# Reordering the load queue, the start-up and the engine queues of a local cross-attention kernel

### What does this kernel compute?

```python
q = split(rmsnorm(x_tokens, gamma_q) @ Wq.T)      # x_tokens [1, 2048, 256]
kn = rmsnorm(ctx, gamma_kv)                       # ctx [1, 1601, 256]
k = split(kn @ Wk.T)
v = split(kn @ Wv.T)
mask = (jnp.abs(ctx_pos - ctx_index_per_token[:, :, None]) <= 1)[:, None]
scores = jnp.einsum('bhqd,bhkd->bhqk', q, k) / math.sqrt(hd)
w = jnp.where(mask, jnp.square(jax.nn.relu(scores)), 0.0)
denom = jnp.maximum(w.sum(-1, keepdims=True), EPS_DEN)
out = jnp.einsum('bhqk,bhkd->bhqd', w / denom, v)
return x_tokens + out.transpose(0, 2, 1, 3).reshape(B, T, D) @ Wo.T
```

### What was edited?

The context and both gammas come in one load on ScalarE's queue instead of two on two queues, so the key weights' load is the first of SyncE's queue. The value weights' load moves ahead of the first x load and of the last index load, 512 KB each. The index spread is cut in two: the first half stands ahead of the context's sum of squares. Five idle matmuls that do no work for the result (two of 256 columns, two of 128, one of 64) are left out. On TensorE q's first tile goes ahead of the shift of the key rows, and q's second tile ahead of the first pick instead of behind it. The register load of `beyond` is moved forward on ScalarE and TensorE. The queues of ScalarE, VectorE, GpSimd and TensorE for the pairs are ordered anew; the operations in them are the same.

```diff
-            sp.dma_start(gammas_cx_t[:, 1], ctx_t_tiles[:, 1, 0:2 + ROW]).then_inc(in_cx_t[1], 16)
             sp.dma_start(wkv[:, :, 0:D], wkv_t_tiles[:, :, 0:D]).then_inc(in_k, 16)
             sp.dma_start(wq[:], wq_t.rearrange("(p c) n -> p c n", p=P)).then_inc(in_q, 16)
             load_x_t(0)
             load_x_t(1)
             sp.dma_start(index_all[:, FIRST:EARLY], index_row[:, FIRST:EARLY].broadcast_to([P, EARLY - FIRST])).then_inc(in_index, 16)
             load_x_t(2)
+            sp.dma_start(wkv[:, :, D:2 * D], wkv_t_tiles[:, :, D:2 * D]).then_inc(in_v, 16)
             load_x(0)
             sp.dma_start(index_all[:, EARLY:T], index_row[:, EARLY:T].broadcast_to([P, T - EARLY])).then_inc(in_index_rest, 16)
-            sp.dma_start(wkv[:, :, D:2 * D], wkv_t_tiles[:, :, D:2 * D]).then_inc(in_v, 16)
             load_x_t(3)
             load_x(1)
...
-            act.dma_start(gammas_cx_t[:, 0], ctx_t_tiles[:, 0, 0:2 + ROW]).then_inc(in_cx_t[0], 16)
+            act.dma_start(gammas_cx_t[:], ctx_t_tiles[:, :, 0:2 + ROW]).then_inc(in_cx_t, 16)
...
-            for c in range(C):
-                act.wait_ge(in_cx_t[c], 16)
+            act.wait_ge(in_cx_t, 16)
             square_context(cx_t, 0)
             scale_context(cx_g, cx_t)
             row_roots(0)
             act.wait_ge(in_q, 16)
             for c in range(C):
                 nc.scalar.activation(wq[:, c], wq[:, c], ACT.Copy, scale=gq[:, c]).then_inc(wq_ready, 1)
+            act.wait_ge(beyond_ready, 1)
+            is_beyond = act.value_load(beyond[0:1, 0:1], min_val=0, max_val=1)
...
             act.wait_ge(rescale_ready, 1)
             round_rows(0, rescale, k_table, 0)
-            act.wait_ge(index_spread, 1)
+            act.wait_ge(index_spread, 2)
             nc.scalar.activation(second_index, spread[1], ACT.Copy).then_inc(second_index_copied, 1)
-            fill_table(table, 0, k_table, 0, (0, 2))
             act.wait_ge(first_q_ready, 1)
             nc.scalar.activation(q[:, 0, 0], ps_qy[:, 0], ACT.Copy).then_inc(first_q_copied, 1)
-            act.wait_ge(beyond_ready, 1)
-            is_beyond = act.value_load(beyond[0:1, 0:1], min_val=0, max_val=1)
+            fill_table(table, 0, k_table, 0, (0, 2))
+            act.wait_ge(q_ready, 1)
+            nc.scalar.activation(q[:, 0, 1], second_q, ACT.Copy).then_inc(q_copied, 1)
...
-            act.wait_ge(q_ready, 1)
-            nc.scalar.activation(q[:, 0, 1], second_q, ACT.Copy).then_inc(q_copied, 1)
             copy_q(1)
-            squares(0)
             weigh(0)
-            squares(1)
             copy_q(2)
             round_rows(1, rescale, v_table, 0)
             nc.scalar.activation(scaled_v, centre[1], ACT.Copy, scale=rescale[:]).then_inc(scaled_v_ready, 1)
+            squares(0)
             weigh(1)
+            squares(1)
             copy_q(3)
+            fill_table(table, 1, v_table, 0, range(NEIGHBOURS))
             squares(2)
-            fill_table(table, 1, v_table, 0, range(NEIGHBOURS))
             weigh(2)
+            copy_q(4)
             squares(3)
-            copy_q(4)
             squares(4)
+            copy_q(5)
             squares(5)
...
+            dve.wait_ge(key_centred, 1)
+            dve.wait_ge(index_spread, 1)
+            nc.vector.tensor_scalar(onehot[:, 0:PAIR], spread[0], key_off_centre[:, 0:1], None,
+                                    ALU.is_equal).then_inc(onehot_ready, 1)
             dve.wait_ge(beyond_ready, 1)
             is_beyond = dve.value_load(beyond[0:1, 0:1], min_val=0, max_val=1)
             dve.wait_ge(rescale_ready, 1)
             split_rows(0, rescale, k_table, 0)
-            dve.wait_ge(key_centred, 1)
-            dve.wait_ge(index_spread, 1)
-            nc.vector.tensor_scalar(onehot[:, 0:PAIR], spread[0], key_off_centre[:, 0:1], None,
-                                    ALU.is_equal).then_inc(onehot_ready, 1)
...
             sum_heads(0)
             multiply_keys(1)
             sum_heads(1)
+            multiply_keys(2)
             invert_total(0)
-            multiply_keys(2)
             sum_heads(2)
+            multiply_keys(3)
             invert_total(1)
-            multiply_keys(3)
             weigh_pair(0)
+            sum_heads(3)
             invert_total(2)
-            sum_heads(3)
+            multiply_keys(4)
             weigh_pair(1)
-            multiply_keys(4)
+            sum_heads(4)
...
             sum_heads(6)
             weigh_pair(5)
             multiply_keys(7)
+            sum_heads_last(0)
             invert_total(6)
-            sum_heads_last(0)
+            sum_heads_last(1)
+            sum_weights_last(0)
             weigh_late(6, 0)
-            sum_weights_last(0)
-            sum_heads_last(1)
+            sum_weights_last(1)
             invert_last(0)
             weigh_late(6, 1)
-            sum_weights_last(1)
+            invert_last(1)
             weigh_late(7, 0)
-            invert_last(1)
             finish_fifth()
...
+            sum_weights(0)
+            pool.wait_ge(v_table["rounded"], 1)
+            pool.wait_ge(scaled_v_ready, 1)
+            nc.gpsimd.tensor_tensor(rows[:, 1], scaled_v, rows[:, 0].bitcast(F32), ALU.subtract).then_inc(v_table["split"], 1)
             add_eps(0)
-            sum_weights(0)
             bound_total(0)
             pool.wait_ge(in_index_rest, 16)
             spot_keys(EARLY, MIDDLE)
-            pool.wait_ge(v_table["rounded"], 1)
-            pool.wait_ge(scaled_v_ready, 1)
-            nc.gpsimd.tensor_tensor(rows[:, 1], scaled_v, rows[:, 0].bitcast(F32), ALU.subtract).then_inc(v_table["split"], 1)
             add_eps(1)
+            sum_weights(1)
             normalise(0)
-            sum_weights(1)
             bound_total(1)
...
             add_eps(5)
+            sum_third(0)
+            add_eps(6)
+            sum_weights(3)
             normalise(2)
-            sum_third(0)
-            sum_weights(3)
+            bound_total(3)
             sum_two(1)
...
-            def spread_index():
+            def spread_index(pair):
 
                 pe.wait_ge(shift_ready, 2)
                 pe.wait_ge(off_centre_ready, 1)
-                for n in range(FIRST // P):
-                    last = nc.tensor.matmul(spread[n // 2][:, n % 2 * P:(n % 2 + 1) * P],
+                for n in (2 * pair, 2 * pair + 1):
+                    last = nc.tensor.matmul(spread[pair][:, n % 2 * P:(n % 2 + 1) * P],
                                             shift[0:REACH, 0, 0, n:n + 1].to_broadcast([REACH, P]), off_centre[:],
                                             start=True, stop=True)
                 last.then_inc(index_spread, 1)
 
             pe.wait_ge(ones_ready, 1)
             stay_awake(WARM_UPS)
+            spread_index(0)
             sum_context(0)
             pe.wait_ge(reach_part_ready, 1)
             pe.wait_ge(ident_ready, 1)
             nc.tensor.transpose(turned_reach, reach_part[:], ident[0:REACH, 0:REACH]).then_inc(reach_part_turned, 1)
-            stay_awake(2)
-            stay_awake(3, HALF)
+            stay_awake(2, HALF)
             pe.wait_ge(in_k, 16)
             pe.wait_ge(cx_g_ready, C)
             project_rows(cx_g, 0, k_table)
-            spread_index()
-            pe.wait_ge(max_ready, 1)
-            stay_awake(2, P)
-            shift_rows(0, k_table, 0)
+            spread_index(1)
+            pe.wait_ge(beyond_ready, 1)
+            is_beyond = pe.value_load(beyond[0:1, 0:1], min_val=0, max_val=1)
             pe.wait_ge(in_x_t[X_T_OF[0]], 16)
             pe.wait_ge(wq_ready, C)
             project_q_tile(0, 0, ps_qy[:, 0]).then_inc(first_q_ready, 1)
-            pe.wait_ge(beyond_ready, 1)
-            is_beyond = pe.value_load(beyond[0:1, 0:1], min_val=0, max_val=1)
+            shift_rows(0, k_table, 0)
+            project_q_tile(0, 1, second_q).then_inc(q_ready, 1)
 
             with pe.If(is_beyond > 0):
                 pe.wait_ge(in_v, 16)
+                pe.wait_ge(q_copied, 1)
                 with pe.Fori(1, BLOCKS) as b:
 
                     pe.wait_ge(far_added, (b - 1) * (2 * PAIRS) + 1)
...
             pe.wait_ge(onehot_ready, 1)
             pe.wait_ge(second_index_copied, 1)
             pick_tile(ps_k, onehot, table, 0, 0).then_inc(first_k_picked, 1)
-            project_q_tile(0, 1, second_q).then_inc(q_ready, 1)
             pick_second(onehot, table).then_inc(k_picked, 1)
             def turn_late(i):
 
...
             project_q(4)
             pe.wait_ge(v_table["ready"], NEIGHBOURS)
             pick_values(0)
+            project_q(5)
             pick_keys(4)
-            project_q(5)
             pick_values(1)
             project_q(6)
             turn(0)
+            project_q(7)
             pick_values(2)
-            project_q(7)
             pick_keys(5)
             turn(1)
             pick_values(3)
             project_out(0, 7)
+            pick_keys(6)
+            project_out(1, 7)
             turn(2)
```

(78 more changed lines are left out.)

### What does the profiler show before the change?

One profiled execution on the slowest core, in us unless ns is written; L12 is line 12 of the kernel. 1 busy time (PEld: TensorE's weight loads), 2 busy tenths in 40 slices (PEclk: granted clock), 3 DMA queues, 4 the chain that ended last, 5 costly groups with the idle time before them and its releaser, 6 DMA issues.

```text
span 61.0 us, 1029 instructions
## 1 busy us (share of the span) xinstructions
PE 55.4 (91%) x287; PEld 44.6 (73%) x287; DVE 48.9 (80%) x57; ACT 30.7 (50%) x90; POOL 42.2 (69%) x83
## 2 busy tenths in 40 slices
PE   3999999899599999999999999899897999999920
PEld 2755777768288987868988878597785986889800
DVE  3253444999969998999999999999999999882530
ACT  0945643036982999859846561563037056055000
POOL 4700053600599799699998999999998489999000
PEclk9999999999999999999999999999999999999998
DMA  0499799999999820000000000004001304005962
GB/s 0 80 314 296 221 263 321 296 367 391 369 347 355 294 103 11 0 0 0 0 0 0 5 0 11 0 0 172 0 0 41 131 0 172 0 32 195 320 233 86
DMA packets 7254, 8.27 MB, mean 136 GB/s; under 512 B 704, under 2 KB 6096, under 8 KB 7248
## 3 DMA queue, kind: packets, MB, share of 16 engines
q1 hardware_dynamic: 6784, 7.90, 39.7%
q10 hardware_dynamic: 464, 0.31, 1.6%
HBM read 6.11 MB, written 2.10 MB: 135 GB/s over the span
## 4 chain that ended last, share of the span: by engine, by line
PE 32%; issue 21%; DVE 18%; DMA 17%; SPq 8%; DVEq 1%
DMA wkv<-wkv_t 17%; PE ps_qy L1074 6%; DVE prod L652 6%; PE ps_qy L1021 6%; DVE score L668 5%; DVE wv L711 5%; PE ps_k L1074 4%; PE ps_k L999 3%; PE ps_t L1057 3%; SPq L303 3%; PE ps_v L999 3%; PE ps_v L1057 2%; PE ps_t L972 2%; DVE inverse L698 2%; PE ps_v L1074 2%
## 5 line engine op out<-in xcount | busy, mean ns | idle before, releaser
L1021 PE MATMUL ps_qy<-wq,xt 128*128 128x256 f32 x60 | 14.5, 383 | 0.4 <-ACT q L474 0.2
L1021 PEld LDWEIGHTS ps_qy<-wq,xt 128*128 128x128 f32 x60 | 11.1, 189 | 2.6 <-issue 1.2
L652 DVE TENSOR_TENSOR prod<-ps_k,q 128x1536 f32<-128x1536 f32 x7 | 12.2, 1745 | 0.6 <-PE ps_k L999 0.5
L711 DVE TENSOR_TENSOR wv<-ps_v,weight_n 128x1536 f32<-128x1536 f32 (+1 forms) x8 | 12.3, 1537 | 0.2 <-PE ps_v L999 0.2
L668 DVE TENSOR_REDUCE score<-prod 128x96 f32<-128x1536 f32 x7 | 12.0, 1719 | 0.2
L1074 PE MATMUL ps_qy<-wo,o_t 128*128 128x256 f32 x48 | 11.4, 381 | 0.1
L1074 PEld LDWEIGHTS ps_qy<-wo,o_t 128*128 128x128 f32 x48 | 8.9, 190 | 1.4 <-issue 0.4
L999 PE MATMUL ps_k<-table,onehot 128*128 128x512 f32 (+1 forms) x34 | 8.6, 372 | 0.2 <-DVE prod L652 0.2
L999 PE MATMUL ps_v<-table,onehot 128*128 128x512 f32 (+1 forms) x28 | 7.0, 372 | 0.3 <-DVE wv L711 0.3
L430 ACT ACTIVATE wkv<-xs 128x256 f32<-128x256 f32 x16 | 6.6, 413 | 1.1 <-DMA xs<-x 0.7
L999 PEld LDWEIGHTS ps_k<-table,onehot 128*128 128x128 f32 x34 | 5.5, 189 | 1.7 <-issue 0.8
(11 more groups left out here) (89 smaller groups left out, 79.2 us busy)
## 6 DMA issues: line engine op xcount, KB each, us to landing
xs<-x SPq DMA_DIRECT2D x4, 512.0 KB, 9.9
xt<-x_t SPq DMA_DIRECT2D x3, 512.0 KB, 8.4
y<-xs SPq DMA_DIRECT2D x6, 256.0 KB, 2.2
wkv<-wkv_t SPq DMA_DIRECT2D x2, 256.0 KB, 6.7
xt<-x_t SPq DMA_DIRECT2D x2, 256.0 KB, 3.7
index_all<-index_row SPq DMA_DIRECT2D x1, 512.0 KB, 10.0
wq<-wq_t SPq DMA_DIRECT2D x1, 256.0 KB, 3.4
index_all<-index_row SPq DMA_DIRECT2D x1, 256.0 KB, 6.3
```

The costliest lines, as they stand in the source:

```text
L652: nc.vector.tensor_tensor(prod[:].rearrange(by_pair, a=2, j=NEIGHBOURS), ps_k[:].rearrange(by_pair, a=2, j=NEIGHBOURS), q[:, p % Q_HELD].u ...
L711: return nc.vector.tensor_tensor(wv[:, p % 2, at].rearrange("p (n d) -> p n d", d=HD), values_bank(p)[:, at].rearrange("p (n d) -> p n d", ...
L1021: last = nc.tensor.matmul(to, xt[:, c, at + a * P:at + (a + 1) * P], wq[:, c], start=c == 0, stop=c == C - 1)
```

### What were the times without the change?

| what | before |
|---|---|
| median of three runs | 62.43 us (62.3 to 62.59) |
| the profiled execution | 62.77 us |
| span of the profiled execution | 61.0 us |
| TensorE matmul (PE) busy | 55.4 us (91%) |
| TensorE weight loads (PEld) busy | 44.6 us (73%) |
| VectorE (DVE) busy | 48.9 us (80%) |
| GpSimd (POOL) busy | 42.2 us (69%) |
| ScalarE (ACT) busy | 30.7 us (50%) |
| read from HBM, written | 6.11 MB, 2.10 MB |

### Did it help?

New time over old: 1.0825, so slower.

The changed kernel is slower by 8.25%: 67.62 us (67.34 to 68.11, four executions) against 62.51 us for the kernel before (62.3 to 62.73, four executions beside it). The ratio is 1.0825, with a 95% interval of 1.0745 to 1.0905.

The account below looks back on a forecast made before the run. VectorE was taken to bound the kernel once started; the start about cancelled, and 0.5 us from the hole plus 0.1 to 0.2 us from new queues gave 62.43 - 0.65 = 61.8 us, range 61.0 to 62.6 us.

Parts of the forecast that it names:

- VectorE bounds the kernel once it has started: Stage from 30 to 42 us: VectorE busy for all 12.00 us, so reordering the same work can win little there.
- The key weights go out 0.45 us earlier: Start: without half of the context's load issued ahead of them, the key weights go out about 0.45 us earlier.
- the first pick stays at 8.9 us: TensorE's start: 8.90 - 0.45 - 0.6 + 1.02 = 8.9 us; VectorE's first product within 0.3 us of 9.94 us.
- The hole before the third pair's product goes, 0.5 us: Before 19 us: the value weights' wait goes, winning 0.5 us on VectorE, which is full to the tail and hands it on.
- The strongest other side: Start and reordered queues: late combined load and a queue wait lose 0.9 us, giving 62.8 us; chance of slower 0.15.

### Why was the prediction wrong?

**The main cause.** TensorE worked at half its pace until about 13.4 us, where the kernel before had its full pace from 5.8 us on. A q tile took 2.08 us instead of 1.03, the key shift 1.84 instead of 1.21, the second q tile 1.55 instead of 1.02, all ahead of VectorE's first product. In the changed kernel with nothing but idle matmuls added, whose loads landed as late, the full clock was granted from 4.57 us on and a q tile took 1.08 us; that kernel took 64.62 us instead of 67.62, and the first product came at 11.27 us instead of 14.39. So 3 of the 5.1 us lost are this pace; by the ratios, 1.0825 and 1.0382, it is 4.4% of 62.4 us, 2.8 us. The Trainium skill says of the clock in TensorE: Matmul & The Clock Gate, section What's actually happening: "the default state is throttled, and activity releases the throttle". The traces agree that the start is slow and the full level comes later, at 5.80 us in the kernel before. Which activity brings it is not shown here. The changed kernel waits 1.85 us for the index part before it has its pace; but with 20 idle matmuls at the start instead of 11, which filled that wait, the one execution still took 67.55 us. The changed kernel was not run again on the chip of the kernel with the matmuls added, so that these, and not the chip, bring the pace early is likely and not shown.

**The second cause.** The rest is mostly late loads. The context, in one load issued in the same moment as 256 KB of key weights on the other queue, landed after 3.4 us instead of 2.1, and the index part behind it after 3.6 us instead of 1.8. With that single edit made to the kernel before, it took 66.24 us against 62.0: the key projection started 1.64 us later, and the full clock was granted from 13.55 us on only. With the one load put first on the same queue as the key weights it landed after 2.4 us: of the 1.3 us by which it was late, 1.0 us is the company. The Trainium skill, DMA: Bandwidth & Descriptors, section Issuing engines are not separate DMA queues, says that transfers started by different engines run on the same 16 DMA engines and interleave; these landings, 3.4 us beside the key weights and 2.4 us ahead of them, agree.

**Two parts of the change each lose the pace alone.** One is the single load, in the kernel before with all its idle matmuls and its old order (four of four executions, 65.95 to 66.62 us). The other is the new order without the five idle matmuls: with the context on time seven of eight executions took 65.57 us or more.

**The sum at the first pick.** It came at 13.65 us instead of 8.90, 4.75 us later. The key projection started 2.06 us later (6.81 against 4.75 us). With the one context load alone it started 1.64 us later, and the other 0.42 us came with the rest of the change, where the index spread stands ahead of the sum of squares. From there to the pick it took 6.84 us, and 3.84 us with the idle matmuls added: 3.00 us of pace. Those 3.84 us stand against 4.15 us in the kernel before, 0.31 us less, and this too is pace: the key projection of the kernel before began at the slow pace and took 1.57 us, this one 1.06. The rest of the stretch is 0.20 us longer in the new order. 2.06 + 3.00 - 0.31 = 4.75. The first product followed the pick after 0.74 us instead of 1.04, which makes it 4.45 us late.

Point by point:

- *VectorE bounds the kernel once it has started, so a new order wins little in the middle.* Right, and it won nothing over the whole. From the first product to the end the changed kernel took 51.21 us, the one before 51.06.
- *The key weights go out 0.45 us earlier.* Right for them (issued at 0.73 instead of 1.18 us, landed after 3.2 us) and without use, as the context beside them became the later of the two.
- *Leaving out idle matmuls and moving half of the index spread takes 0.6 us off TensorE's way, q's second tile puts 1.02 us back, and the first pick stays at 8.9 us.* This step failed. It counted each matmul at the duration it had in the kernel before. The durations doubled, and the first pick came at 13.65 us. At full pace the figure can be had: with the context in two loads again and the five idle matmuls back, the one profiled execution had the first pick at 8.87 and the first product at 9.61 us. The step took the idle matmuls as time spent and gave TensorE's pace no price. Taking them out is by itself mostly not enough to lose it: with nothing but these five taken out of the kernel before, eight of ten executions took 61.58 to 63.38 us and two about 65 us.
- *The hole before the third pair's product goes, 0.5 us.* Right in its mechanism: no wait is left at the value projection, and from first product to that product it is 7.49 us instead of 8.19. What failed is that VectorE hands it on to the end. Counted from the first product, the eighth pair's product was only 0.38 us ahead (35.89 against 36.27 us), and from there to VectorE's first addition to the output the reordered calls took 7.53 us instead of 6.92. That is 0.23 us behind, and the two kernels of the new order that had the full pace show the same. Which of the reordered calls costs it was not isolated.
- *The strongest other side: the combined load, in company with the key weights, lands late; 62.8 us.* The mechanism was named and came. It was mis-sized: 1.3 us on the landing of the context and 1.64 us on the key projection against 0.9 us allowed in all, and the price of the pace was missing from it.

What stays open is what decides whether the pace comes early. With the loads on time the new order still lost it in nine of twelve executions by their times (two of four with the five idle matmuls, seven of eight without), and the kernel before took no more than 63.52 us in any of 24. Pauses alone do not explain it: in one of these traces no wait of TensorE between 1 and 5 us was longer than 0.12 us, and the full level came at 13.53 us.

### What carries over to other kernels?

Before idle matmuls are cut or a first load is moved, look for what TensorE would then wait on while it comes to its pace, and price the matmuls behind it at the slow duration as well; here that was 3 us, as the slow pace lasted until about 13.4 us. Run such a kernel several times, because one execution does not tell: ten of one kernel took 61.58 to 65.09 us. Do not issue a large load beside a small one that all engines wait for: 0.45 us won for the large one cost the small one 1.3 us. And do not put a call that waits for its data ahead of one that is ready, in a queue that is served in order; here it came with 0.42 us.

### What did the hardware show beyond that?

- The granted clock can read 1.00 in every stage while TensorE works at half pace: in the changed kernel, whose trace has no record of the clock, it does, with q tiles of 2.08 us. The duration of a weight load tells it: four of 128 columns took 1.35 us at the start of the changed kernel, and 0.74 us in the kernel before. In the one trace that recorded the lower level, 0.50, during the work they took 1.40 us.
- The clock can fall again although TensorE has paused only briefly: in that trace the full level came at 3.88 us, TensorE stood for 0.16 us before the key projection and for 0.37 us before the key shift at 6.53 us, and the granted clock fell to 0.50 at 7.30 us and came back at 10.71 us.
- Whether the pace is reached early differs between executions of one kernel, and this can show as separate groups of times: 62.7, 62.91, 64.94 and 66.07 us for one and the same kernel.
